# Choosing the scale rows of a 4-bit weight by matmul inside a convolution, with its gathers and VectorE work reordered

### Which function is being tuned?

```python
# first layer: convolution of three taps, then q, k, v and attention in blocks of 128 tokens
x = lax.conv_general_dilated(inputs, conv_w, window_strides=(1,), padding='SAME', ...) + conv_b
...
# second layer, feed-forward part (HIDDEN 512, INTER 1376, 4 groups of input rows)
def _dequant(qw, qz, sc, g_idx):
    wq = qw[:, None, :] >> shifts[None, :, None] & NIB
    ...
    zq = qz[:, :, None] >> shifts[None, None, :] & NIB
    zq = zq.reshape(qz.shape[0], -1).astype(jnp.float32) + 1.0
    return sc[g_idx] * (wq - zq[g_idx])
w_gu = _dequant(qweight_gu, qzeros_gu, scales_gu, g_idx_gu)
inter = jnp.einsum('bsh,hf->bsf', x, w_gu)
gate, up = (inter[..., :INTER], inter[..., INTER:])
h = jax.nn.silu(gate) * up
w_d = _dequant(qweight_down, qzeros_down, scales_down, g_idx_down)
return jnp.einsum('bsf,fh->bsh', h, w_d)
```

### What does the change do?

K-rows 0 and 1 no longer gather their scales; only their zeros are gathered. `choose` compares the group index of each row with the partition's number (a 0/1 table, `chosen`), the small table of scales is loaded four times at partitions 0, 32, 64 and 96, and TensorE multiplies the two (`scales_chosen`, three groups of four matmuls with four rows each) after steps 2, 4 and 5 of the twelve of the convolution; ScalarE copies the results into gu. K-row 2's gather no longer waits for `rest_in`, k-row 3's comes after step 1 of the loop. VectorE makes k-rows 0 to 2 before the attention loop, and k-row 3 at the start of the second layer. In the second layer the banks of q and k change, `value_rows` moves between the remainders `rest`, and gate_up(1) waits for fewer of them. The two adapter matmuls move one step later.

```diff
-    EARLY = 1
-    S_PREPARED = {1: 1, 4: 2}
-    S_SCALED = {2: (1, 0), 3: (1, 1), 5: (2, 0), 6: (2, 1)}
-    GATHER_AFTER = {1: rest_in[1], 2: rest_in[4], 3: rest_in[6]}
+    SELECTED = 2
+    GROUPS = ((0, 512), (512, 1024), (1024, GU_COLS // 2))
+    CHOICE = ((XT, XT + 1, XT + 2, XT + 3),) * len(GROUPS)
+    GROUP_AFTER = (2, 4, 5)
+    S_GATHER = {1: 3}
...
+        if k < SELECTED:
+            dve.wait_ge(group_out, KD * (len(GROUPS) - 1) + 2 * k + half + 1)
...
+        sp.dma_start(sh[:], index_in).then_inc(index_loaded, 16)
+        sp.dma_start(xin[0:P, 0, :], x[0:P, :]).then_inc(x_in[0], 16)
+        for r in range(KD):
+            sp.dma_start(tab[P // KD * r:P // KD * r + G_GU, :], gu_table[:, r % 2 * GU_COLS // 2:(r % 2 + 1) * GU_COLS // 2]).then_inc(tab_in, 16)
...
+            packed(n - 1)
...
         def gather(k):
-            pool.indirect_dma_start(gu[:, k, :], None, gu_table, bass.IndirectOffsetOnAxis(idx[:, k:k + 1], 0)).then_inc(gu_in[k], 16)
+            first, table = (GU_COLS, gu_zeros) if k < SELECTED else (0, gu_table)
+            pool.indirect_dma_start(gu[:, k, first:GU_ROW], None, table, bass.IndirectOffsetOnAxis(idx[:, k:k + 1], 0)).then_inc(gu_in[k], 16)
...
-        gather(0)
+        for k in range(SELECTED):
+            gather(k)
...
-        for k in range(1, KD):
-            if k in GATHER_AFTER:
-                pool.wait_ge(GATHER_AFTER[k], 16)
-            gather(k)
+        pool.wait_ge(conv_in[1], 16)
+        gather(SELECTED)
         for s in range(STEPS):
...
+            if s in S_GATHER:
+                gather(S_GATHER[s])
...
+        def spread_out(n):
+            first, end = GROUPS[n]
+            for r in range(KD):
+                c = r % 2 * GU_COLS // 2
+                act.wait_ge(group_full, KD * n + r + 1)
+                act.activation(gu[:, r // 2, c + first:c + end], ps[:, CHOICE[n][r], 0:end - first], ACT.Copy).then_inc(group_out, 1)
...
+        def choose():
...
+            dve.tensor_copy(near[:], ir[:]).then_inc(choice_chain, 1)
...
+            dve.tensor_scalar(near[:], near[:], float(-G_GU), float(G_GU - 1), ALU.max, ALU.min).then_inc(choice_chain, 1)
...
+            dve.tensor_scalar(same[:], near[:], group, None, ALU.is_equal).then_inc(choice_chain, 1)
...
+            dve.scalar_tensor_tensor(chosen[:], near[:], wrapped, same[:], ALU.is_equal, ALU.add).then_inc(choice_chain, 1)
...
+        choose()
         indices()
         norm()
...
+        for k in range(SELECTED):
+            prepared(k)
+        for k in range(SELECTED + 1):
+            if k == SELECTED:
+                prepared(k)
             for half in range(2):
                 gu_scaled(dve, k, half)
...
+        def scales_chosen(n):
...
+            for r in range(KD):
+                if n > 0:
+                    pe.wait_ge(group_out, KD * (n - 1) + r + 1)
+                own = slice(P // KD * r, P // KD * r + G_GU)
+                pe.matmul(ps[:, CHOICE[n][r], 0:end - first], chosen[own, :], tab[own, first:end], start=True, stop=True).then_inc(group_full, 1)
...
+                    if j * KD + k in GROUP_AFTER:
+                        scales_chosen(GROUP_AFTER.index(j * KD + k))
...
             if s == STEPS:
-                adapters(0)
                 out_proj(1, slice(0, L), PAIRED)
             if s == STEPS + 1:
+                for t in range(NT):
+                    adapters(t)
...
                 added(0)
-                adapters(1)
...
-    XT, QK, V = ((OUT, MM + 1), (SC + 1, OUT)), (ACC, ACC + 1, SC, MM + 1), (MM, OUT + 1)
+    XT, QK, V = ((OUT, SC), (SC + 1, OUT)), (MM + 1, ACC, ACC + 1, SC), (MM, OUT + 1)
...
+        nibbles, turned, split, summed, scaled = keep["gu_steps"]
+        for k in LATE:
+            nibbles(dve, k)
...
+                scaled(dve, k, half)
+        d_nibbles()
         dve.wait_ge(s_["xt_done1"], 2 * NCH)
...
         for u in range(NQK):
             rest(u)
-            for f, a in between.get(u, ()):
-                f(dve, *a)
-        for c in range(NCH):
-            value_rows(c)
+            if u % 2 and u < 2 * NCH:
+                value_rows(u // 2)
         d_prepared()
...
                 if m == 1:
-                    pe.wait_ge(s_["r_ready"], NQK)
+                    pe.wait_ge(s_["r_ready"], 2)
...
         def down(n):
+            if n == 0:
+                pe.wait_ge(s_["r_ready"], NQK)
```

More of the change, by code:

```diff
@@ L89 @@
 N_INDEX = KD + FT
-C_SHIFT, C_LOW, C_ONES, N_CONTROL = N_INDEX, N_INDEX + 1, N_INDEX + 2, N_INDEX + 3
+C_SHIFT, C_LOW, C_ONES, C_GROUP, C_WRAPPED, N_CONTROL = N_INDEX, N_INDEX + 1, N_INDEX + 2, N_INDEX + 3, N_INDEX + 4, N_INDEX + 5
 B_CONV, B_Q, B_K, B_V, B_O, B_Q1, B_K1 = 0, 3, 11, 19, 27, 28, 32
@@ L151, in layer0 @@
 def layer0(nc, ctx, at, ps, x, w_conv_in, w_rest_in, bias_f, proj_b, base_b, ident, ident_bf, causal, iota8,
-           w1_in, gu_packed_in, d_packed_in, gu_table, d_table, index_in, keep):
+           w1_in, gu_packed_in, gu_table, gu_zeros, index_rows, d_packed_in, d_table, index_in, keep):
     x1, idf, w_conv, xin, w1, gu, idx, w1_loaded, w, dpk, sh, bf = (keep[n] for n in "x1 idf w_conv xin w1 gu idx w1_loaded w_rest dpk sh bf".split())
@@ L163, in layer0 @@
     o, brow2, neg = at.row(at.stage + KEYS_AT + 6 * GU_COLS, (("o", [P, NPAIR, L], F32), ("brow2", [P, D], F32), ("neg", [P, HG * P], BF16)))
+    tab, = at.row(at.stage + 4 * (KD * LC + 3 * L + 2 * NPAIR * L), (("tab", [P, GU_COLS // 2], F32),))
+    ir, near, same, chosen = at.row(at.stage + 4 * (KD * LC + 3 * L + 2 * NPAIR * L + 3 * HG * P + 2 * HG * P + NPAIR * L), (
+        ("ir", [P, P], I32), ("near", [P, P], F32), ("same", [P, P], F32), ("chosen", [P, P], F32)))
     idb = sb("idb", [P, P], BF16)
@@ L197, in layer0 @@
     gu_in = [sem(f"gu_in{k}") for k in range(KD)]
+    rows_in, tab_in, choice_chain, group_full, group_out = (sem(n) for n in "rows_in tab_in choice_chain group_full group_out".split())
     zeroed, kh_zeroed, mhalf_set, brow_ready = sem("zeroed"), sem("kh_zeroed"), sem("mhalf_set"), sem("brow_ready")
@@ L277, in packed @@
             sp.dma_start(pk[:, k, :], gu_packed_in[:, k * GU_COLS // 4:(k + 1) * GU_COLS // 4]).then_inc(packed_in[k], 16)
-        for t in (0, 2):
-            sp.dma_start(xin[0:tile_rows(t), t, :], x[t * P:t * P + tile_rows(t), :]).then_inc(x_in[t], 16)
+        sp.dma_start(sh[:], index_in).then_inc(index_loaded, 16)
+        sp.dma_start(xin[0:P, 0, :], x[0:P, :]).then_inc(x_in[0], 16)
+        for r in range(KD):
+            sp.dma_start(tab[P // KD * r:P // KD * r + G_GU, :], gu_table[:, r % 2 * GU_COLS // 2:(r % 2 + 1) * GU_COLS // 2]).then_inc(tab_in, 16)
         sp.dma_start(idf[:], ident).then_inc(ident_in, 16)
@@ L285, in on_sync @@
             sp.dma_start(w_conv[:, c], w_conv_in[:, c]).then_inc(conv_in[n], 16)
-            if n == 1:
-                packed(0)
+            packed(n - 1)
         sp.dma_start(bf[:], bias_f).then_inc(const_in, 16)
@@ L299, in on_sync @@
         rest(3)
-        packed(1)
         rest(4)
-        packed(2)
         rest(5)
@@ L316, in rows @@
         def rows(n):
-            pool.indirect_dma_start(keep["d"][:, n, :], None, d_table, bass.IndirectOffsetOnAxis(idx[:, KD + n:KD + n + 1], 0)).then_inc(keep["d_in"][n], 16)
+            pool.indirect_dma_start(keep["d"][:, n, :], None, d_table, bass.IndirectOffsetOnAxis(idx[:, KD + n:KD + n + 1], 0)).then_inc(keep["d_in"], 16)
         def scaled_back(t):
@@ L401, in outputs @@
                                bias=bias(B_V + 2 * hg + hp)).then_inc(o_ready, 1)
-        act.dma_start(sh[:], index_in).then_inc(index_loaded, 16)
-        act.dma_start(xin[0:tile_rows(1), 1, :], x[P:P + tile_rows(1), :]).then_inc(x_in[1], 16)
+        act.dma_start(ir[:], index_rows).then_inc(rows_in, 16)
+        for t in range(1, NTC):
+            act.dma_start(xin[0:tile_rows(t), t, :], x[t * P:t * P + tile_rows(t), :]).then_inc(x_in[t], 16)
         def projected(t):
@@ L411, in on_act @@
             act.activation(xT[:, k, :], ps[:, XT + k, 0:LC], ACT.Copy).then_inc(xT_act, 1)
+        for n in range(len(GROUPS)):
+            spread_out(n)
         act.wait_ge(const_in, 16 * N_CONST)
@@ L472, in norm @@
                 dve.tensor_scalar(v, v, mv[0:tile_rows(t), t, 0:1], rstd[0:tile_rows(t), t:t + 1], ALU.subtract, ALU.mult).then_inc(xn_ready, 1)
+        def choose():
+            group, wrapped = (sh[:, n:n + 1].bitcast(F32) for n in (C_GROUP, C_WRAPPED))
+            dve.wait_ge(index_loaded, 16)
+            dve.wait_ge(rows_in, 16)
+            dve.tensor_copy(near[:], ir[:]).then_inc(choice_chain, 1)
+            dve.wait_ge(choice_chain, 1)
+            dve.tensor_scalar(near[:], near[:], float(-G_GU), float(G_GU - 1), ALU.max, ALU.min).then_inc(choice_chain, 1)
+            dve.wait_ge(choice_chain, 2)
+            dve.tensor_scalar(same[:], near[:], group, None, ALU.is_equal).then_inc(choice_chain, 1)
+            dve.wait_ge(choice_chain, 3)
```

(48 more changed lines are left out.)

### What did one profiled run look like?

The page is one execution under the profiler, slowest core; times in us unless marked ns, Lnnn a source line. Parts: engine busy times, 40 slices in busy tenths (PEclk is TensorE's granted clock), DMA queues, the critical chain, the costliest instruction groups (busy, mean ns, idle before and its releaser), DMA issues.

```text
span 204.2 us, 3123 instructions; the slowest of 8 cores (197.5 to 204.2 us)
## 1 busy us (share of the span) xinstructions
PE 171.5 (84%) x1234; PEld 129.6 (63%) x1234; DVE 113.6 (56%) x207; ACT 56.2 (28%) x155; POOL 68.6 (34%) x64
## 2 busy tenths in 40 slices
PE   0399999992899956878999809997999999999990
PEld 0378888771657534546959407886687778977630
DVE  2711903469687991154026878697655978344410
ACT  2010023482333244122003445482202234020000
POOL 0650010102321798442605797710003274030200
PEclk9999888999699995899999985988899999999998
DMA  6799999999998206703731259484000000000002
GB/s 134 235 323 320 323 317 323 319 332 304 342 296 312 90 0 101 184 27 96 102 129 43 77 131 231 140 215 96 3 0 3 0 0 3 0 3 0 0 0 106
DMA packets 10514, 28.90 MB, mean 141 GB/s; under 512 B 1602, under 2 KB 4930, under 8 KB 9476
## 3 DMA queue, kind: packets, MB, share of 16 engines
q1 hardware_dynamic: 8756, 18.70, 31.0%
q0 software_dynamic: 1456, 9.73, 17.3%
q10 hardware_dynamic: 288, 0.27, 0.4%
HBM read 26.60 MB, written 2.10 MB: 141 GB/s over the span
## 4 chain that ended last, share of the span: by engine, by line
PE 48%; DMA 20%; SPq 11%; DVE 6%; POOL 6%; ACT 3%; issue 3%; DVEq 0%
DMA w_rest<-w_rest_in 14%; PE ps L1251 12%; PE ps L1258 10%; SPq L295 5%; PE ps L1188 5%; DMA kb<-qk_dram 3%; DMA qk_dram<-qk 3%; POOL qk L918 2%; PE ps L1207 2%; PE ps L1224 2%; PE ps L764 2%; POOL vb L948 2%; PE ps L729 2%; PE ps L752 2%; DVE gu L263 2%
## 5 line engine op out<-in xcount | busy, mean ns | idle before, releaser
L1251 PE MATMUL ps<-xT,gu 128*128 128x256 f32 x176 | 43.6, 408 | 5.7 <-DVE yf L1041 5.7
L1251 PEld LDWEIGHTS ps<-xT,gu 128*128 128x128 f32 x176 | 36.3, 207 | 15.3 <-issue 10.0
L1258 PE MATMUL ps<-d,h 128*128 128x512 f32 x44 | 21.0, 611 | 0.0
L652 PE MATMUL ps<-xT,w_conv 128*128 128x256 f32 x72 | 19.1, 436 | 0.2 <-ACT xT L411 0.2
L652 PEld LDWEIGHTS ps<-xT,w_conv 128*128 128x128 f32 x72 | 15.9, 222 | 3.0 <-ACT xT L411 0.2
L391 ACT ACTIVATE prob<-ps,nmx 128x128 f32<-128x128 f32 x32 | 11.3, 366 | 22.2 <-DVE nmx L558 22.0
L324 POOL DMA_INDIRECT gu<-gu_table,idx x4 | 4.0, 1008 | 39.7 <-DMA w_rest<-w_rest_in 34.7
L1122 DVE SCALAR_TENSOR_TENSOR gs<-th,ps 128x256 f32<-128x256 f32 x11 | 4.6, 419 | 20.4 <-ACT th L1007 20.4
L1188 PE MATMUL ps<-xT,w 128*128 128x128 f32 x128 | 14.8, 276 | 0.6 <-ACT xT L1011 0.6
L1188 PEld LDWEIGHTS ps<-xT,w 128*128 128x128 f32 x128 | 14.4, 192 | 1.1 <-issue 0.6
L263 DVE SCALAR_TENSOR_TENSOR gu<-pk,gu 128x1408 f32<-128x1408 uint8 x8 | 13.6, 1714 | 0.1
(11 more groups left out here) (136 smaller groups left out, 316.8 us busy)
## 6 DMA issues: line engine op xcount, KB each, us to landing
w<-w_in SPq DMA_DIRECT2D x3, 1024.0 KB, 29.2
w_rest<-w_rest_in SPq DMA_DIRECT2D x5, 512.0 KB, 18.7
w_conv<-w_conv_in SPq DMA_DIRECT2D x4, 576.0 KB, 13.0
qk_dram<-qk SPq DMA_DIRECT2D x8, 192.0 KB, 4.1
qb<-qk_dram SPq DMA_DIRECT2D x6, 256.0 KB, 5.2
kb<-qk_dram SPq DMA_DIRECT2D x6, 256.0 KB, 5.5
pk<-gu_packed_in SPq DMA_DIRECT2D x4, 352.0 KB, 17.7
w_rest<-w_rest_in SPq DMA_DIRECT2D x1, 1024.0 KB, 16.2
```

The costliest lines, as they stand in the source:

```text
L652: last = pe.matmul(ps[:, CONV[m], 0:L], w_conv[:, c + m * W:c + (m + 1) * W], xT[:, k, j:j + L], start=first, stop=end)
L1251: last = pe.matmul(ps[:, MM + m % 2, up * L:(up + 1) * L], gu_tile(m, k, up), xT[:, k, :], start=(k == 0), stop=(k == KD - 1))
L1258: last = pe.matmul(ps[:, ACC + t, :], h[:, n % NH, t * P:(t + 1) * P], d[:, n, 0:D], start=(n == 0), stop=(n == FT - 1), skip_group_check= ...
```

### What were the times without the change?

| | |
|---|---|
| time, median of 3 | 205.69 us (205.08 to 206.78) |
| profiled execution: its time, span of its slowest core | 206.48 us, 204.2 us |
| busy: PE, DVE, ACT, POOL | 84%, 56%, 28%, 34% |
| convolution (L652), 72 records | 10.99 to 30.14 us, 0.2 us idle before them |
| last matmul of the first layer (L770) | ends at 93.55 us |
| scores of the second layer (L1207) start | 141.11 us |
| bytes read and written, all queues | 28.90 MB |

### What was predicted before the run?

It took GpSimd's gather wait and VectorE's scaling in the first layer's loop, and kb's return before the second layer's scores, as bounds. 6 + 1 + 1.5 - 11 = -2.5 us gave 203.2 us, range 198.5 to 208.3.

### What happened to the run time?

Faster: a run takes 3.9% less time than it did.

The kernel after takes 198.88 us in the median against 206.24 us for the kernel before beside it: a ratio of 0.961, 95% interval 0.954 to 0.969. Medians in this document hold a few runs in which the cores of one die ran at a lower clock; ratios leave those out, so judge by the ratios. The profiled execution of the kernel after took 198.03 us, its slowest core (core 0) spans 196.1 us, and its eight cores lie between 194.1 and 196.1 us, where those of the kernel before lie between 197.5 and 204.2 us.

A forecast was written before the change was run, and what follows sets the result against it.

The forecast's parts named there:

- the likeliest case: Whole kernel: the terms sum to -2.5 us, so 203.2 us; chances 0.45 faster, 0.28 within 1%, 0.27 slower.
- The second layer was to cost 1.5 us more: Second layer: kb about 1 us later behind the second value row, plus clock lost to longer idling; 1.5 us more.
- the stretch behind the scores: Second layer, from the scores to the end: the prediction named no term for it.
- the four prices added up for the loop: First layer's attention: wait 4.6, slow matmuls about 2, scaling 3.6, adapters about 1, together 11 us less.
- 4.6 for GpSimd's wait: First layer's attention: TensorE no longer waits for probabilities while GpSimd awaits a weight load before a gather; 4.6 us less.
- 2 for slow matmuls behind it: First layer's attention: matmuls after that wait run slowly, four transposes in 0.66 us; about 2 us less.
- 3.6 for the scaling: Attention loop: VectorE's scaling of gu, twice in the chain of waits, moves into the convolution; 3.6 us less.
- 1 for the adapters: Attention loop: the adapters moved behind hT save about 1 us.
- the overlap of pairs: Convolution: twelve added four-row matmuls, 9.5 us one after another, overlap in pairs on separate array parts; 6 us more.
- The strongest way to be slower: Convolution: four-row matmuls do not overlap and run below full clock; 10.5 instead of 6 us, 208 us total.
- The comparisons delay the norm by 1 us: Before the convolution: the comparisons ahead of the norm add about 1 us.
- TensorE's wait for yf: Second layer: the 5.69 us wait goes, but comes back at the scores, which still wait for kb.

### Why was the prediction right about the direction and wrong about the size?

Forecast: 203.2 us, 2.5 us less than before. Measured: 198.88 us, 0.961 of the time before, 7.4 us less in the medians. The direction was right; 198.88 us lies just inside the range of 198.5 to 208.3 us, but the likeliest case was a third of the gain. Two steps failed on the slowest core. The second layer was to cost 1.5 us more and took 0.4 us less up to its scores; and the stretch behind the scores, which the forecast put at nothing without a reason, was 3.2 us shorter. These two are 5.1 of the 5.6 us by which the span fell further than forecast. A third step, the four prices added up for the loop, is wrong in its mechanism, though its total came out.

**The main cause of the measured gain** is that the first layer's attention loop got shorter, from 60.9 to 53.8 us in the middle core and from 63.4 to 52.1 us in the slowest. In the kernel before three things ended that loop at about the same time: GpSimd's wait for a weight load ahead of a gather, VectorE's unpacking and scaling of two k-rows (128 of the weight's 512 input rows each), and the landing of the bias rows that GpSimd adds in step 4. With the gather moved alone the loop took 60.5 us in the middle core; with VectorE's work cut to a few columns alone, 58.8; with both, 59.3, because GpSimd then waited 5 to 11 us for the bias rows; with the residual and the bias rows loaded earlier as well, 52.4 us on every core. The kernel after removes all three: the gather stands behind step 1, VectorE works during the convolution, and the bias rows, issued at 39 to 40 us on the slowest core, land 12.9 to 16.6 us later, before step 4 asks for them at 68.71 us (27 to 31 us later on the slowest core before). 2.7 MB less in the queues and the later gather are the likely reasons for that; no run separates them. Of the change itself, VectorE's new place is the largest part: with its work put back into the loop alone the kernel was 10 us slower (1.011 against 0.961 of the time before). Choosing the scales on TensorE is what pays for it: with the rows gathered as early instead, the convolution waited 5.5 to 8.2 us for its own weights, and the kernel took 0.988 of the time before.

Point by point:

- *The loop gets 11 us shorter: 4.6 for GpSimd's wait, 2 for slow matmuls behind it, 3.6 for the scaling, 1 for the adapters.* The total was right for the slowest core (11.3 us) and 4 us too large for the middle one (7.1). The step behind it was wrong: the four prices were added as if each stood alone, and they do not add up. The wait taken away alone was worth 0.4 us of the loop, since TensorE then waited 3.41 us for queries behind VectorE's preparation and another 2.2 to 3.9 us later; VectorE's work cut alone was worth 2.1 us, and its place in the kernel after 10 us, not 3.6. The third end, the bias rows, was not seen at all. It costs the slowest core before nothing, which is the core that the forecast read, but six of the other cores wait 0.6 to 2.0 us for it, and the wait grows to 1.4 to 4.5 us with the gather moved and to 5 to 11 us with VectorE's work cut as well. The 0.66 us that the forecast gave for slow matmuls is a row at nearly full speed (0.60 us in the kernel after); the slow ones stand behind it, where the granted clock is at the lower of its two levels from 52.4 to 55.9 us. The adapters were tried alone in no run; with the three ends gone and the adapters left where they were, TensorE still waited 0.9 us for their input, and in the kernel after it does not. That the total fits the slowest core is luck.
- *The twelve four-row matmuls cost 6 us by the overlap of pairs.* They cost 3.7 us (1.07, 1.07 and 1.55, on every core): four on separate rows of the array run together, not two. In the middle core the convolution grew by as much: it takes 21.9 us, against 17.9 to 18.5 in the runs that keep the old one at the full clock. The estimate does not follow from its own rows either: 0.66 of 0.9 would make the 9.5 us 7.0 and not 6. The strongest way to be slower, no overlap and 10.5 us, did not come.
- *The comparisons delay the norm by 1 us.* The convolution started 3.2 us later on the slowest core and 2.6 in the middle. The comparisons took 1.2 us; then VectorE waited 1.91 us for x, whose load now shares its start with the tables; without the choice, its comparisons and its tables the convolution started at 12.2 us in the middle core instead of 13.8.
- *In the second layer TensorE's wait for yf comes back ahead of the scores, which still wait for kb (the second layer's keys, back from DRAM), 1.5 us more.* This is the term with the wrong sign. The wait came back, 7.01 us instead of 5.69, but ahead of the third gate_up matmul group. The last part of k was ready 31.0 us after the first layer's end, 1.1 us later than before (29.9), as forecast; yet kb's loads were issued 35.5 us after it (37.8 before), because its stores landed sooner, and no core waited for kb (0.5 to 1.9 us before). To the scores it took 0.4 us less on the slowest core and 1.4 less in the middle. With the second layer put back, the kernel took 0.971 instead of 0.961, so some 2 us of the gain may be this reorder's; the intervals overlap.
- *Behind the scores nothing changes.* The forecast had no term for it, and 3.2 us of the slowest core's gain lie there. 1.0 us is TensorE's: from the scores to its last matmul the granted clock was 0.97 before and 1.00 after. On the slowest core before it stood at 0.81 until 8.2 us after the scores had started, one of the stretches at 0.81 that this profiled execution alone shows; why is open, and that the change took it away is not shown. (Cores 4 and 5 before were also at the lower level for 3.4 us behind their wait for kb, and no core waits for kb after.) 2.2 us are the output's landing, 5.35 us after the last matmul in core 2 before and 3.20 in core 0 after; why is open.

On the slowest cores the sum of the measured terms is 3.2 + 3.6 - 11.3 - 0.4 - 3.2 = -8.1 us, the difference of the spans; the forecast had 1 + 6 - 11 + 1.5 = -2.5. So the terms that failed in size are the four-row matmuls and the start, which nearly cancel (-2.4 and +2.2), and, with the wrong sign or left out, everything from the second layer on (5.1 us). In the middle core the spans fell by 5.0 us, and there the loop's term is the one that is furthest off (7.1 instead of 11).

### What carries over to other kernels?

A chain of waits shows what ended last, not what stands just behind it. Before adding up the prices of several waits in one loop, ask of each what would end there if it were gone, the landing time of every load that the loop still needs above all; here three ends stood within a few microseconds, and one or two of them taken away bought 0.4 to 2.1 us of the 8.5 that all three bought. Look at more than the slowest core, too: the end that the forecast missed costs that core nothing and shows on six others.

Work on an engine that is idle in one stage and full in the next is worth moving, if its inputs can be there in time; making the inputs on the core from a small table can be cheaper than fetching them, when the queues are the busier side (3.7 us of TensorE against 8.0 us of a convolution that waits for its weights).

### What did the runs show of the hardware?

Four fp32 matmuls on four rows each, at partitions 0, 32, 64 and 96 and into four banks, took 1.07 us together, where two full ones of the same 512 columns take 1.72 us. With the third group TensorE waited for ScalarE's copies (2.06 us for four). The Trainium skill says this too, TensorEngine Tiling (Array Packing), section "PSUM Bottleneck": after such a speedup the copies out of PSUM may be what limits.

VectorE and GpSimd can lengthen each other's work. With the gather moved alone, a scaling of 1.61 us that began at 70.40 us beside an addition on GpSimd took 2.23 us, and a normalising of 1.04 us that began at 71.11 us beside this scaling took 2.42 us. Each is longer by nearly the time that it overlaps with the one that began first (0.62 of 0.75 us, 1.38 of 1.52). The Trainium skill, GPSIMD Engine Reference, section "Key points", names shared SBUF interfaces between the two; the rows agree that work on both gets longer, and do not show which interface it was.

The output's landing has two lengths, which nothing here explains: in the kernel before 4.8 to 5.4 us from the last matmul to the end of the span on four cores and 3.2 on the other four, in the kernel after 3.2 to 3.3 on all, and in the kernel before with all three ends taken away 5.1 to 5.4 on five.
